# A new order of the parts of a step in the four compute queues of two transformer stacks

### Which function is being tuned?

```python
def attn_layer(x, Wqkv, qs, ksc, Wo):
    q, k, v = jnp.split(x @ Wqkv, 3, -1)          # 16 heads of 64, model width 128
    q = l2norm(q) * qs; k = l2norm(k) * ksc
    q = q * cos * scale + rotate_half(q) * sin * scale
    k = k * cos / scale + rotate_half(k) * sin / scale
    return local_attention(q, k, v) @ Wo          # windows of 32, each with the one before

def ffn_layer(x, g, bln, W1, b1, W2, b2):
    xn = (x - mu) / jnp.sqrt(var + 1e-05) * g + bln
    a, gate = jnp.split(xn @ W1 + b1, 2, -1)
    return a * jax.nn.gelu(gate, approximate=False) @ W2 + b2

for i in range(6):
    x = attn_layer(shift_tokens(x), ...) + x
    x = ffn_layer(shift_tokens(x), ...) + x
...
x = x + gla(layernorm(x)); x = x + ffn_stack(layernorm(x))
x = x + mamba(layernorm(x)); x = x + ffn_stack(layernorm(x))
```

### What does the change do?

In `pe_stack`, `act_stack`, `dve_stack` and `pool_stack` the lines of a turn are put in another order, for both stacks. Some parts also move to the turn before or after (the shift of their step changes), and the bounds of the loops follow. The parts themselves, their waits, the buffers and the DMA queue are unchanged.

```diff
@@ -576,61 +576,62 @@
         def pe_stack(k):
             (first, end), on = STACKS[k], steps_of(k)
             if k == 0:
-                for step in range(first - 2, end - -2):
-                    on(step + 1, pe_proj, 1)
-                    on(step - 2, pe_wo, 0)
-                    on(step, pe_qk_t, 0)
-                    on(step - 2, pe_wo, 1)
-                    on(step, pe_qk_t, 1)
-                    on(step + 1, pe_proj, 2)
-                    on(step - 2, pe_center)
-                    on(step, pe_qk_t, 2)
-                    on(step, pe_qk_t, 3)
-                    on(step + 1, pe_proj, 3)
-                    on(step - 2, pe_var)
-                    on(step - 1, pe_probs_t, 0)
-                    on(step, pe_mask)
-                    on(step, pe_scores, 0)
-                    on(step - 2, pe_gate)
-                    on(step - 2, pe_up)
-                    on(step, pe_scores, 1)
+                for step in range(first - 2, end + 2):
+                    on(step + 1, pe_proj, 4)
+                    on(step - 2, pe_down)
                     on(step - 1, pe_probs_t, 1)
-                    on(step - 2, pe_down)
-                    on(step + 1, pe_proj, 4)
                     on(step + 1, pe_proj, 5)
+                    on(step + 2, pe_proj, 0)
                     on(step - 1, pe_pv, 0)
                     on(step - 1, pe_pv, 1)
                     on(step - 1, pe_pv, 2)
+                    on(step + 2, pe_proj, 1)
                     on(step - 1, pe_pv, 3)
-                    on(step + 2, pe_proj, 0)
+                    on(step + 1, pe_qk_t, 0)
+                    on(step + 2, pe_proj, 2)
+                    on(step - 1, pe_wo, 0)
+                    on(step + 1, pe_qk_t, 1)
+                    on(step - 1, pe_wo, 1)
+                    on(step + 1, pe_qk_t, 2)
+                    on(step + 1, pe_qk_t, 3)
+                    on(step - 1, pe_center)
+                    on(step + 2, pe_proj, 3)
+                    on(step + 1, pe_mask)
+                    on(step - 1, pe_var)
+                    on(step + 1, pe_scores, 0)
+                    on(step + 1, pe_scores, 1)
+                    on(step - 1, pe_gate)
+                    on(step - 1, pe_up)
+                    on(step, pe_probs_t, 0)
             else:
-                for step in range(first - 1, end - -2):
+                for step in range(first - 0, end + 3):
+                    on(step - 3, pe_wo, 0)
+                    on(step - 3, pe_wo, 1)
+                    on(step - 1, pe_proj, 4)
+                    on(step - 3, pe_center)
+                    on(step - 3, pe_var)
+                    on(step - 1, pe_mask)
+                    on(step - 1, pe_proj, 5)
+                    on(step - 3, pe_gate)
+                    on(step - 3, pe_up)
+                    on(step - 1, pe_qk_t, 0)
+                    on(step - 1, pe_qk_t, 1)
+                    on(step - 3, pe_down)
+                    on(step - 1, pe_qk_t, 2)
+                    on(step - 1, pe_qk_t, 3)
+                    on(step, pe_proj, 0)
+                    on(step, pe_proj, 1)
+                    on(step - 1, pe_scores, 0)
+                    on(step - 2, pe_probs_t, 0)
                     on(step - 2, pe_probs_t, 1)
-                    on(step, pe_proj, 1)
-                    on(step - 1, pe_mask)
-                    on(step - 1, pe_scores, 0)
+                    on(step - 1, pe_scores, 1)
                     on(step, pe_proj, 2)
-                    on(step - 1, pe_scores, 1)
                     on(step - 2, pe_pv, 0)
+                    on(step, pe_proj, 3)
                     on(step - 2, pe_pv, 1)
-                    on(step, pe_proj, 3)
                     on(step - 2, pe_pv, 2)
                     on(step - 2, pe_pv, 3)
-                    on(step - 2, pe_wo, 0)
-                    on(step - 2, pe_wo, 1)
-                    on(step, pe_proj, 4)
-                    on(step - 2, pe_center)
-                    on(step - 2, pe_var)
-                    on(step, pe_proj, 5)
-                    on(step - 2, pe_gate)
-                    on(step, pe_qk_t, 0)
-                    on(step - 2, pe_up)
-                    on(step, pe_qk_t, 1)
-                    on(step, pe_qk_t, 2)
-                    on(step - 2, pe_down)
-                    on(step, pe_qk_t, 3)
-                    on(step - 1, pe_probs_t, 0)
-                    on(step + 1, pe_proj, 0)
+
 
 
         def act_xs(s):
@@ -734,38 +735,46 @@
             (first, end), on = STACKS[k], steps_of(k)
             act_exp_table()
             if k == 0:
-                for step in range(first - 1, end - -2):
+                for step in range(first - 1, end + 3):
+                    on(step, act_square, 2)
+                    on(step - 3, act_center)
+                    on(step - 1, act_qk_t, 3)
+                    on(step - 3, act_rstd)
+                    on(step, act_square, 3)
+                    on(step - 3, act_gelu_table)
+                    on(step - 3, act_gelu)
+                    on(step - 3, act_exp_table)
+                    on(step - 2, act_probs_t, 0)
+                    on(step, act_v, 0)
                     on(step + 1, act_xs)
-                    on(step, act_v, 0)
+                    on(step - 2, act_probs_t, 1)
+                    on(step, act_v, 1)
+                    on(step + 1, act_square, 0)
+                    on(step - 1, act_exp_odd)
+                    on(step + 1, act_square, 1)
                     on(step - 2, act_out_t, 0)
-                    on(step, act_v, 1)
+                    on(step, act_qk_t, 0)
+                    on(step - 2, act_out_t, 1)
                     on(step - 1, act_exp_even)
-                    on(step + 1, act_square, 0)
-                    on(step + 1, act_square, 1)
-                    on(step - 2, act_out_t, 1)
-                    on(step, act_qk_t, 0)
                     on(step, act_qk_t, 1)
-                    on(step + 1, act_square, 2)
-                    on(step - 2, act_center)
                     on(step, act_qk_t, 2)
-                    on(step, act_qk_t, 3)
-                    on(step - 2, act_rstd)
-                    on(step + 1, act_square, 3)
-                    on(step - 2, act_gelu_table)
-                    on(step - 2, act_gelu)
-                    on(step - 1, act_probs_t, 0)
-                    on(step - 2, act_exp_table)
-                    on(step - 1, act_probs_t, 1)
-                    on(step, act_exp_odd)
             else:
-                for step in range(first - 1, end - -3):
+                for step in range(first - 0, end + 3):
+                    on(step - 3, act_gelu)
+                    on(step - 1, act_v, 1)
+                    on(step - 1, act_qk_t, 0)
+                    on(step - 1, act_qk_t, 1)
+                    on(step, act_xs)
+                    on(step - 1, act_qk_t, 2)
+                    on(step - 1, act_qk_t, 3)
+                    on(step, act_square, 0)
                     on(step, act_square, 1)
                     on(step - 2, act_probs_t, 0)
                     on(step - 2, act_probs_t, 1)
+                    on(step - 3, act_exp_table)
                     on(step, act_square, 2)
-                    on(step - 3, act_exp_table)
+                    on(step, act_square, 3)
                     on(step - 2, act_out_t, 0)
-                    on(step, act_square, 3)
                     on(step - 2, act_out_t, 1)
                     on(step - 1, act_exp_odd)
                     on(step - 2, act_center)
@@ -773,14 +782,7 @@
                     on(step - 2, act_rstd)
                     on(step - 2, act_gelu_table)
                     on(step, act_v, 0)
-                    on(step - 2, act_gelu)
-                    on(step, act_qk_t, 0)
-                    on(step, act_v, 1)
-                    on(step, act_qk_t, 1)
-                    on(step, act_qk_t, 2)
-                    on(step + 1, act_xs)
-                    on(step, act_qk_t, 3)
-                    on(step + 1, act_square, 0)
+
 
 
         def dve_tables(s):
@@ -904,45 +906,45 @@
         def dve_stack(k):
             (first, end), on = STACKS[k], steps_of(k)
             if k == 0:
-                for step in range(first - 1, end - -2):
-                    on(step + 1, dve_tables)
-                    on(step - 2, dve_third)
+                for step in range(first - 3, end + 2):
+                    on(step + 1, dve_rotate, 1)
+                    on(step - 1, dve_sub)
                     on(step - 1, dve_den)
-                    on(step + 1, dve_rotate, 0)
-                    on(step + 1, dve_sumsq, 0)
                     on(step - 2, dve_mid)
-                    on(step + 1, dve_rotate, 1)
                     on(step + 1, dve_sumsq, 1)
+                    on(step + 1, dve_sumsq, 2)
                     on(step + 1, dve_rotate, 2)
-                    on(step + 1, dve_sumsq, 2)
```

(60 more changed lines are left out.)

### Where does the old version spend its time?

The page is one execution under the profiler, slowest core; times in us unless marked ns, Lnnn a source line. Parts: engine busy times, 40 slices in busy tenths (PEclk is TensorE's granted clock), DMA queues, the critical chain, the costliest instruction groups (busy, mean ns, idle before and its releaser), DMA issues. The chain is left out here.

```text
span 1048.1 us, 36429 instructions; the slowest of 8 cores (1028.5 to 1048.1 us)
## 1 busy us (share of the span) xinstructions
PE 892.7 (85%) x14603; PEld 665.0 (63%) x14603; DVE 755.8 (72%) x1483; ACT 696.2 (66%) x1783; POOL 634.4 (61%) x544
## 2 busy tenths in 40 slices
PE   6868999989999999997897776888888888888875
PEld 2337887878788788776442233666666666666665
DVE  2687898979989998973249956676767777677732
ACT  3236888878879897984365424575767767766753
POOL 0557797868777887873016725666567666765430
PEclk9898999999999999997799986999989999999976
DMA  5613444334425344351100002342432433223210
GB/s 151 169 43 81 103 98 112 95 78 125 107 62 145 91 107 102 84 133 48 61 0 1 0 0 67 73 121 73 109 86 72 118 92 107 58 59 96 49 42 8
DMA packets 62653, 84.50 MB, mean 81 GB/s; under 512 B 14996, under 2 KB 33816, under 8 KB 62360
## 3 DMA queue, kind: packets, MB, share of 16 engines
q1 hardware_dynamic: 62488, 82.19, 30.8%
HBM read 37.90 MB, written 0.20 MB: 36 GB/s over the span
## 5 line engine op out<-in xcount | busy, mean ns | idle before, releaser
L978 POOL TENSOR_TENSOR qk_rows<-rot_products 128x512 f32<-128x512 f32 x168 | 215.2, 1281 | 118.8 <-DVE rot_products L804 118.0
L804 DVE TENSOR_TENSOR rot_products<-psum,rot_scaled 128x1024 f32<-128x1024 f32 x168 | 203.8, 1213 | 60.8 <-ACT squares L664 33.8
L986 POOL TENSOR_TENSOR qk_rows<-qk_rows,rnorm 128x512 f32<-128x512 f32 x168 | 180.8, 1105 | 42.0 <-DVE rnorm L838 42.0
L444 PE MATMUL psum<-wqkv_hi,xs_hi 128*128 128x512 f32 x252 | 123.1, 489 | 29.7 <-ACT v_rows L672 13.3
L664 ACT ACTIVATE squares<-psum 128x512 f32<-128x512 f32 x168 | 101.1, 602 | 54.4 <-PE psum L448 51.2
L529 PE MATMUL psum<-probs_t,v_pairs 64*64 64x32 f32 x5376 | 98.2, 223 | 24.6 <-issue 22.8
L529 PEld LDWEIGHTS psum<-probs_t,v_pairs 64*64 64x64 f32 x5376 | 89.7, 138 | 42.8 <-issue 41.2
L541 PE MATMUL psum<-o_t,wo 128*128 128x128 f32 x672 | 101.4, 305 | 15.6 <-ACT o_t L704 15.5
L811 DVE TENSOR_REDUCE sumsq<-squares 128x8 f32<-128x512 f32 x168 | 113.6, 676 | 0.0
L471 PE MATMUL psum<-ident,qk_rows 128*128 128x128 f32 x672 | 102.8, 286 | 8.6 <-POOL qk_rows L986 8.5
L541 PEld LDWEIGHTS psum<-o_t,wo 128*128 128x128 f32 x672 | 94.0, 214 | 23.3 <-issue 19.4
(11 more groups left out here) (157 smaller groups left out, 1830.4 us busy)
## 6 DMA issues: line engine op xcount, KB each, us to landing
v_pairs<-v_rows SPq DMA_DIRECT2D x672, 64.0 KB
wqkv_staged<-in_Wqkv SPq DMA_DIRECT2D x36, 512.0 KB, 4.5
wo<-in_Wo SPq DMA_DIRECT2D x12, 512.0 KB, 4.9
w<-in_W SPq DMA_DIRECT2D x12, 341.0 KB, 4.8
qk_scale<-in_qk_scale SPq DMA_DIRECT2D x12, 128.0 KB, 4.0
w<-in_W SPq DMA_DIRECT2D x12, 128.0 KB
mb_bc_pick<-in_mb_bc_pick SPq DMA_DIRECT2D x1, 1024.0 KB, 4.7
gla_v_w<-in_gla_v_w SPq DMA_DIRECT2D x1, 512.0 KB, 6.1
```

The source lines that it names most:

```text
L444: PE.matmul(bank_c, xh, hi, start=True, stop=False)
L804: V.tensor_tensor(m["mm"][:, c % 2, :, :].rearrange("p a (h e) -> p a h e", e=DH), ps, cos_sin, ALU.mult)\
L978: G.tensor_tensor(m["qk"][:, s % 2, c * CH:(c + 1) * CH].rearrange(half, a=2, e=DH // 2), cos, sin[:, :, ::-1, :], ALU.add).then_inc(S["ad ...
L986: G.tensor_tensor(part, part, m["rn"][:, s % 2, HC * c:HC * c + HC].unsqueeze(2).to_broadcast([P, HC, DH]), ALU.mult).then_inc(S["rot_done ...
```

### What were the times without the change?

| | us |
|---|---|
| median of 3 runs | 1050.22 |
| lowest to highest | 1046.41 to 1055.53 |
| profiled execution, own time | 1050.27 |
| its span (slowest core; the cores lie between 1028.5 and 1048.1) | 1048.1 |
| TensorE busy, 0 to 125 us (norm, linear attention, the first steps) | 99.88 of 125 |
| TensorE busy, 125 to 500 us (first stack) | 346.33 of 375 |
| TensorE busy, 500 to 640 us (norm, Mamba, norm) | 113.65 of 140 |
| TensorE busy, 640 to 1020 us (second stack) | 315.64 of 380 |

### Faster or slower?

New time over old: 1.025, so slower.

The kernel became slower: 1077.39 us (median of 5 runs, 1069.15 to 1085.72) against 1055.53 us for the kernel before in the same series (1046.41 to 1058.83). The ratio is 1.025, with a 95% interval from 1.020 to 1.031; it is taken over the executions in the chip's faster state alone, so it isn't the quotient of the two medians.

The account below looks back on a forecast made before the run. It took TensorE to bound the first stack and a loop from the MLP to the next tile's projection the second. Nothing in the first and 18 x 0.45 us = 8 us in the second gave 1042 us, range 1022 to 1066.

Parts of the forecast that it names:

- What bounds the stacks.: First stack: TensorE, busy 282.0 of 300 us, at most 1 us a step to win; second: a loop from MLP to next projection.
- In the first stack I count nothing: the work is the same, the holes are small, and new small waits replace old ones.: First stack, some 18 us of TensorE holes over some 18 steps: the new order was counted as no gain or loss.
- The second stack wins 0.45 us in each of 18 turns, 8 us.: Second stack's MLP: "up" done some 0.6 us earlier lets the hidden product end about 0.45 us earlier; 8 us over 18 steps.
- The handover itself: Second stack: with "up" directly after "gate", the hidden product's parts follow GELU's closely, ending near 787.9 instead of 788.39.
- The row maximum, the subtraction and the weight copy "just fit" ahead of the residual sum.: Second stack, VectorE's queue: these three, now ahead of the residual sum, just fit by their durations; no cost counted.
- The strongest way to the other side: First stack: ScalarE's 2.3 us exponentials expose 0.8 us in 24 steps (19 us), second's gain eaten: 1069 us; slower by over 1%: 0.27.

### Why was the prediction wrong?

The forecast was 1042 us, a gain of 8 us, with 1022 to 1066 as the range; the kernel took 1077.39. The main cause of the slowdown is the place of the weight preparation in the queues: while a stack computes one layer, VectorE copies the next layer's staged weights, GpSimd computes their remainder and with that frees the buffer for the next load. With VectorE's copy (first stack) and GpSimd's remainder (second stack) put back by one turn of the loop and all else of the change kept, the kernel took 1055.23 us against 1054.91 before (ratio 1.0005, 0.996 to 1.005); the change as a whole took 1077.39 (ratio 1.025). With these two moves alone in the old kernel it took 1137.2 us.

- *What bounds the stacks.* I said that the first stack is close to TensorE's own time, with 1 us a turn to win. Nothing measured speaks against it: no order tried made its turns shorter than before (17.36 us; with the weight copy put back 17.40).
- *"In the first stack I count nothing: the work is the same, the holes are small, and new small waits replace old ones."* This is the step that failed. The copy of the staged weights moved one turn nearer to the load that feeds it; VectorE waited for that DMA 9.1 us in five waits on the slowest core (none before), with the next rotation behind each, up to 4.07 us at once. The first stack grew from 450.9 to 469.0 us, and 13.5 us of these 18.1 came back with the copy's old distance. I had counted only compute parts and never asked, for a part that consumes a transfer, how long before it the transfer is issued.
- *The second stack wins 0.45 us in each of 18 turns, 8 us.* This term failed too. In the changed kernel the remainder, a turn later, held SyncE at the load of the next weights. The copies of v for the attention product (`v_pairs`), behind that load in SyncE's queue, were issued 7.6 to 10 us late; ScalarE waited for them ahead of GELU; and the scales for q and k (`qk_scale`), behind them again, made VectorE wait 20.0 us in four waits. The stack took 426.5 us instead of 421.0. SyncE's queue wasn't in the diff, and I left it out of the sum. The handover itself did tighten as I had said: with "up" directly behind "gate" and the remainder put back, GELU releases the hidden product after 0.24 us of idle time, where "up" released it after 1.31 before, and the stack takes 414.3 us, 6.7 us less than before. That this is near 8 us is luck: the nine turns from step 28 to 36 take 193.9 us against 192.1 before, and the gain lies in the first four turns (78.7 us against 81.5), the last four, which have no weight parts (83.2 against 86.0), and behind the last step's first projection chunk (58.7 against 62.1).
- *The row maximum, the subtraction and the weight copy "just fit" ahead of the residual sum.* They do: in the changed kernel, with all three there, TensorE waits 0.61 us ahead of "gate" in a turn, before 1.02. With the remainder put back it waits 1.65, and the trace has the reason: a small operation of VectorE, 0.18 us elsewhere, takes up to 1.91 us while the remainder runs on GpSimd (no run took this away). I had no term for one engine's part holding another's without a semaphore.
- *The strongest way to the other side* named ScalarE's exponentials between the first square and the copies of the output. Their place is tight, but in the changed kernel the output product had no such wait; it appeared, with 1.1 us in each turn, only when the next projection chunk was put behind three quarters of the attention product (first stack 494.7 us). The direction of the rival was the one that came, by another mechanism.

Left open: the first stack with the copy put back is still 4.6 us longer than before (455.5 against 450.9, cores from 452.8 to 467.4). Its middle turns are alike; the difference lies behind the last step's first projection chunk, 67.1 us to the end of the stack against 61.4, of which the first five turns give 1.5 back. Which part of the new order costs this wasn't tried.

The Trainium skill, "PSUM — Partial Sum Buffer", section "Engine vs sequencer instructions", calls the queues of ScalarE, VectorE and GpSimdE "strict FIFO". The trace agrees: GELU stood behind a copy of `v_rows` that waited 1.84 us for a DMA, the hidden product behind tables that waited 4.16 us, and the rotation behind a weight copy that waited 4.07 us.

### What carries over to other kernels?

When the order of a queue is changed, list first the parts that wait for a transfer or free a buffer for one, and measure for each the distance from the issue of the transfer to its use; compute parts come second. A part that frees a buffer sets when the DMA queue goes on, and all later transfers in that queue, related or not, inherit its delay (here 7.6 to 10 us). Look also at what will run beside the moved part: the remainder put back held a small operation of VectorE for some 1.6 us (median of 100 cases). Compare the waits of SyncE's queue before and after: here one row going from 3.2 to 122.8 us named the cause in the second stack, while TensorE's busy time in the first stack hardly moved (282.0 to 281.2 of 300 us).

### What did the runs show of the hardware?

The 16 copies of `v_pairs` (64 KB each) occupy SyncE's queue for 9.9 to 13.7 us in each step of the changed kernel, 11.3 in the median, or some 0.7 us each, so anything behind them is issued at least that late.

VectorE's operation on 128x32 numbers (`minus_sumsq`) took 0.67 to 1.91 us instead of 0.18 in the 100 cases in which it started while GpSimd's `wqkv_lo` ran (the changed kernel with the weight parts put back, second stack, eight cores), and ended 0.035 to 0.044 us behind it each time. Not every operation of VectorE was held so: its sums of squares (`sumsq<-squares`) started beside `wqkv_lo` 121 times in the same kernel and took 0.68 us as ever.

In the profiled execution of the kernel before with the two moves alone, the mean granted clock of the cores was 0.89 to 0.92, where the kernel before had 0.94 to 0.97. In its second stack (700 to 1060 us) it was 0.89, with TensorE busy 270.8 of 360 us; the kernel before had 0.96 there, with 296.0 of 350. These are means over both levels of the clock, 1.2 and 2.4 GHz. Part of the longer time may be this.
